# Moving three result stores behind the last mask load, and the final two to ScalarE's queue

**Profile.** How to read it: one execution, slowest core, us unless ns; L and a number is a source line. 1 busy time by engine, 2 the same in 40 slices (tenths; PEclk the granted TensorE clock), 3 DMA queues, 4 the chain that set the end, 5 groups by cost and what they waited for, 6 DMA issues and landing times.

```text
span 101.3 us, 1166 instructions
## 1 busy us (share of the span) xinstructions
PE 81.8 (81%) x454; PEld 34.3 (34%) x454; DVE 49.0 (48%) x68; ACT 36.6 (36%) x29; POOL 19.5 (19%) x19
## 2 busy tenths in 40 slices
PE   0179801999979899989989998999899898958670
PEld 0127701346423442343334324423433342314220
DVE  5032005002791695098249608932962687075541
ACT  1402310005970492078029405550907270514300
POOL 6068099005000310050013005000500310000000
PEclk9999995569999999999999999999999999999998
DMA  0999999999999999999999999999999999999921
GB/s 28 363 392 422 361 422 429 432 418 424 409 422 430 418 416 419 418 421 418 413 418 434 424 410 415 421 424 411 418 436 418 418 409 423 393 381 362 348 89 52
DMA packets 9675, 38.93 MB, mean 384 GB/s; under 512 B 1350, under 2 KB 2630, under 8 KB 6087
## 3 DMA queue, kind: packets, MB, share of 16 engines
q1 hardware_dynamic: 9136, 38.80, 94.5%
q10 hardware_dynamic: 534, 0.07, 0.4%
HBM read 36.77 MB, written 2.10 MB: 384 GB/s over the span
## 4 chain that ended last, share of the span: by engine, by line
DMA 35%; PE 32%; SPq 15%; DVE 12%; issue 2%; ACT 1%; ACTq 1%; DVEq 0%
DMA raw<-in_mask_Bx4096x_ik_dram 21%; DMA cw_in<-in_L_cond_weights_dram 14%; PE lin L386 13%; PE sg L393 12%; SPq L176 6%; SPq L147 5%; DVE raw L315 5%; SPq L151 4%; DVE xs L306 3%; PE mix L401 3%; PE misc L414 2%; DVE bd L322 1%; DVE wT L297 1%; ACT raw L237 1%; PE lin L393 1%
## 5 line engine op out<-in xcount | busy, mean ns | idle before, releaser
L386 PE MATMUL lin<-wT,xT 128*128 128x512 f32 x64 | 31.2, 633 | 5.2 <-DVE wT L297 5.2
L237 ACT ACTIVATE raw<-raw 128x2048 f32<-128x2048 int32 (+2 forms) x18 | 29.9, 1692 | 13.6 <-DMA raw<-in_mask_Bx4096x_ik_dram 13.6
L393 PE MATMUL sg<-raw,xT 128*32 128x512 f32 (+1 forms) x256 | 28.0, 569 | 1.8 <-DVE raw L315 1.2
L315 DVE TENSOR_SCALAR raw<-raw 128x2048 f32<-128x2048 int32 (+2 forms) x18 | 26.8, 1492 | 2.3 <-DMA raw<-in_mask_Bx4096x_ik_dram 2.3
L209 POOL TENSOR_TENSOR xs<-xs,bias_all 128x512 f32<-128x512 f32 x8 | 10.2, 1273 | 57.5 <-PE trp L376 57.5
L386 PEld LDWEIGHTS lin<-wT,xT 128*128 128x128 f32 x64 | 12.9, 204 | 21.5 <-issue 20.0
L234 ACT ACTIVATE xT<-trp 128x512 f32<-128x512 f32 x8 | 4.8, 597 | 36.3 <-PE trp L376 36.3
L306 DVE SCALAR_TENSOR_TENSOR xs<-sg,coeff_tok,xs 128x512 f32<-128x512 f32 (+1 forms) x8 | 5.7, 717 | 22.0 <-PE sg L393 22.0
L393 PEld LDWEIGHTS sg<-raw,xT 128*32 128x32 f32 x256 | 7.8, 109 | 21.3 <-issue 17.4
L401 PE MATMUL mix<-xs,bd 128*128 128x512 f32 (+1 forms) x16 | 8.4, 605 | 3.8 <-DVE xs L306 3.8
L302 DVE TENSOR_TENSOR xs<-lin,xs 128x512 f32<-128x512 f32 x8 | 5.5, 690 | 10.2 <-PE lin L386 10.2
(11 more groups left out here) (35 smaller groups left out, 22.6 us busy)
## 6 DMA issues: line engine op xcount, KB each, us to landing
raw<-in_mask_Bx4096x_ik_dram SPq DMA_DIRECT2D x31, 1024.0 KB, 22.4
xs<-in_x_dram SPq DMA_DIRECT2D x8, 256.0 KB, 22.3
out_dram<-xs SPq DMA_DIRECT2D x7, 256.0 KB, 8.6
w_in<-in_L_cond_W_dram SPq DMA_DIRECT2D x1, 1024.0 KB, 5.5
raw<-in_mask_Bx4096x_ik_dram SPq DMA_DIRECT2D x2, 512.0 KB, 16.5
out_dram<-xs SPq DMA_DIRECT2D x2, 128.0 KB, 1.7
cw_in<-in_L_cond_weights_dram ACTq DMA_DIRECT2D x1, 64.0 KB, 14.0
cond_row<-in_itok_B_dram ACTq DMA_DIRECT2D x1, 0.1 KB
```

The lines of the kernel that those rows point to most:

```text
L237: nc.scalar.activation(signs(first, n, t0, t1, lo, hi), raw[:, first:first + n, t0:t1, lo:hi], ACT.Copy, bias=-1.0, scale=2.0).then_inc(co ...
L315: nc.vector.tensor_scalar(signs(first, n, t0, t1, lo, hi), raw[:, first:first + n, t0:t1, lo:hi], 2.0, -1.0, ALU.mult, ALU.add).then_inc(c ...
L386: last = nc.tensor.matmul(lin[g % 2][:, :], xT[:, g % 2, t, :], wT[:, t, :], start=(t == 0), stop=(t == T - 1))
L393: last = nc.tensor.matmul(bank[S * b:S * b + S, 0:hi - lo], xT[:, g % 2, t, S * b:S * b + S], signs(slot(g, b), 1, t, t + 1, lo, hi).rearr ...
```

**Old kernel.**

| | before |
|---|---|
| median of 3 runs | 103.06 us (103.0 to 103.27) |
| profiled execution: time, span | 103.07 us, 101.3 us |
| TensorE matmuls busy | 81.8 us (81%) |
| DVE busy | 49.0 us (48%) |
| ScalarE busy | 36.6 us (36%) |
| moved by DMA | 38.93 MB, mean 384 GB/s |
| of that written | 2.10 MB |
| stores, issue to landing | 256 KB x7: median 8.6 us; 128 KB x2: 1.7 us |

**Reference program.**

```python
# x: (32, 32, 512) f32; mask: (32, 512, 512) int32; coeff: (32,); W: (512, 512); b: (512,)
# weights: (16, 32, 32); cond: (32,) int32
sign = (2 * mask - 1).astype(f32)
x = x + einsum('bsi,oi->bso', x, W) + b + einsum('bsi,bio->bso', x, sign) * coeff[:, None, None]
x = x + einsum('bct,bcd->bdt', x, weights[cond])
```

**Change tried.** The stores of groups 0, 1 and 2, which stood between the mask loads in SyncE's program, now stand behind the last mask load, ahead of those of groups 3 to 6, which already stood there. The two half stores of the last group are issued by ScalarE, behind its last convert, and so go through ScalarE's DMA queue. SyncE still waits for all nine stores at the end.

```diff
@@ -163,13 +163,10 @@
                     load_mask(g, b)
             for g in range(RING, LAST):
                 load_x(g + 1)
-                if g > RING:
-                    store(g - RING - 1)
 
                 sp.wait_ge(sg_done, g - RING + 1)
                 for b in range(BG):
                     load_mask(g, b)
-            store(LAST - RING - 1)
             sp.wait_ge(sg_done, LAST - RING + 1)
             k = slot(LAST, 0)
             for n in range(2):
@@ -179,12 +176,8 @@
             for n in range(2):
                 sp.dma_start(raw[:, k:k + BG, 3, n * HALF:(n + 1) * HALF], tail_v[:, :, 3, n * HALF:(n + 1) * HALF])\
                   .then_inc(tail3_landed[n], 16)
-            for g in range(LAST - RING, LAST):
+            for g in range(LAST):
                 store(g)
-            for n in range(2):
-                sp.wait_ge(y_ready, LAST + n + 1)
-                sp.dma_start(out_v[LAST, :, n * HALF:(n + 1) * HALF], xs[:, LAST, n * HALF:(n + 1) * HALF])\
-                  .then_inc(stored, 16)
             sp.wait_ge(stored, 16 * (G + 1))
 
         @block.gpsimd
@@ -254,6 +247,10 @@
             for n in range(2):
                 act.wait_ge(tail3_landed[n], 16)
                 convert(k, 1, 3, 4, n * HALF, (n + 1) * HALF)
+            for n in range(2):
+                act.wait_ge(y_ready, LAST + n + 1)
+                act.dma_start(out_v[LAST, :, n * HALF:(n + 1) * HALF], xs[:, LAST, n * HALF:(n + 1) * HALF])\
+                   .then_inc(stored, 16)
 
         @block.vector
         def _(dve):
```

**Predicted.** The prediction took the load stream to bound the kernel near its end; masks about 1.9 us earlier would let TensorE reach the last left half at 93.3, not 94.69, so 103.06 - 1.4 = about 101.7 us, range 101.2 to 102.5.

**After the run.**

| | before | after |
|---|---|---|
| median of 5 runs | 103.06 us (102.88 to 103.27) | 102.22 us (101.5 to 102.46) |
| ratio to before | | 0.99, interval 0.986 to 0.9941 |
| profiled execution: time, span | 103.07, 101.3 us | 101.83, 100.0 us |

The median is within the predicted range, and the runs scatter more than those of before. Measured once more, beside the experiments, it took 101.43 us against 102.97, a ratio of 0.985 (0.9829 to 0.9871). A run more than 1.5% above the fastest of its kernel counts as slow, and the ratios leave such runs out.

What follows compares the result with a forecast made beforehand.

Steps and rivals of the forecast that it cites:

- The step on the loads: SyncE's load stream: three 256 KB stores taken out, 0.62 us each at 420 GB/s, land the last masks about 1.9 us earlier.
- The step on TensorE: Groups 6 and 7: signed matmuls start 0.45 us earlier, left half of t = 3 at about 93.3, not 94.69; end moves 1.4 us.
- the sum: End of the kernel: 103.06 less the 1.4 us gained on TensorE's way to the left half, about 101.7 us.
- The step on the seven stores: Behind the last load: same total bytes, SyncE's queue empty around 96.5, before the right half's store at about 97.8.
- The prediction's other side: Kernel end: seven stores well below 348 GB/s delay the final store; about 103.5 us at 250 GB/s; chance of slower 0.04.

**Why the prediction was right, and what it left out.**

**The main cause.** The loads of the masks set the end before, and they were held up by three stores of 256 KB that stood between them. With only these three moved behind the last load, the kernel took 101.47 us, against 103.04 measured beside it. The whole change took 102.22 against 103.06 in its first measurement and 101.43 against 102.97 in its second. With only the two half stores issued by ScalarE it took 103.09 against 103.04. So the reordering is the whole gain, and the other queue neither gives nor costs anything that could be measured. The gain stops short of the 1.74 us by which the last mask came earlier, because TensorE's own work, with DVE's adds between, then sets the end.

**The step on the loads held.** The prediction gave 0.62 us to each store and 1.9 us to the three, from their bytes alone. The last mask's convert started 1.74 us earlier (95.15 to 93.41), 0.58 us to a store. It also said that SyncE's own waits for finished results at these stores cost nothing. No run took them away alone, but the views of SyncE's waits (in total, times, longest, in us) leave them little. The first line is of before, the second of after, and L151 is the line that issues the whole stores:

```profile
SPq L151 <- DVE xs L311: 1.2, 2, 0.9
SPq L151 <- DVE xs L308: 0.9, 1, 0.9
```

The wait of 0.9 us is in both, so 0.3 us is all that went, and the bytes account for more than the 1.74 us by themselves.

**The step on TensorE held, and was the one that mattered.** The prediction said that not all of this arrives, since TensorE works without a gap up to group 6, and it put the left half of the last piece at 93.3. It came at 93.42, and the trace after has no wait of TensorE for a mask between the first group's signed matmuls and there. "Without a gap" is not quite what the trace of before shows: TensorE waits 0.27 to 0.36 us for DVE's add ahead of the combine of each of the groups 0 to 5. These waits belong to the chain and stayed as they were, so they leave the sum untouched. The sum was 0.45 us at group 6 and about 0.97 in the last group. Counted from the first group's signed matmuls, the traces give 0.51 and 0.97, together 1.48 us. These matmuls started 0.21 us later in the profile after (30.28 for 30.07), which left 1.27 at the left half and 1.24 at the end (103.07 to 101.83).

Loading 2 MB less, so that the last mask came 4.6 us earlier still, brought 0.13 us. Three extra matmuls of 2.58 us in all made TensorE's way 2.57 us longer in the trace and raised the median by 2.2 us, from 101.43 to 103.65. One extra matmul of 0.86 us in the kernel before cost nothing (103.08 against 103.04), because there the waits for masks took up what reached them. The limit has passed from the loads to TensorE, with little room between them.

The profiled executions give the sum of the end, in us. "Group 0 signed" and "left half" are starts on TensorE, "last convert" is the start of ScalarE's last convert, and "time" is the execution's own.

| kernel | group 0 signed | left half, t = 3 | difference | last convert | time |
|---|---|---|---|---|---|
| before | 30.07 | 94.69 | 64.62 | 95.15 | 103.07 |
| before, half stores on ScalarE | 29.84 | 94.48 | 64.64 | 94.96 | 102.91 |
| before, one extra matmul | 29.72 | 94.64 | 64.92 | 95.14 | 103.00 |
| changed | 30.28 | 93.42 | 63.14 | 93.41 | 101.83 |
| changed, measured again | 30.58 | 93.73 | 63.15 | 93.45 | 102.13 |
| changed, half stores on SyncE | 30.20 | 93.36 | 63.16 | 93.42 | 101.73 |
| changed, 2 MB less of loads | 30.01 | 93.16 | 63.15 | 88.83 | 101.57 |
| changed, one extra matmul | 29.12 | 93.11 | 63.99 | 93.47 | 101.51 |
| changed, three extra matmuls | 30.62 | 96.34 | 65.72 | 93.55 | 104.74 |

From the left half to the end it is 8.4 us in every row (103.07 - 94.69 = 8.38, 101.83 - 93.42 = 8.41, 104.74 - 96.34 = 8.40). In the changed kernel the way to the left half is 63.15 us plus what was added on TensorE, wherever the masks are. In the kernel before it is whatever brings it to 94.5 to 94.7, the time of the masks, from starts that lie 0.35 us apart. In its first row that is 64.62 - 63.15 = 1.47 us more than TensorE needs, and this is what the change could bring at most in that execution, with TensorE's start where it was.

**The step on the seven stores held.** The prediction let SyncE's queue run empty at about 96.5, before the last half store. In the profile after, DMA is busy throughout 94 to 96 us, at 384 GB/s. It is busy for 0.40 of 96 to 98, and of the 0.29 MB moved there 0.13 MB are the first half store, so the seven stores were nearly done at 96. The last half store is issued at 97.9, by ScalarE in the changed kernel and by SyncE where only the three stores moved, and the span ends 2.0 to 2.1 us later, as before (99.2 to 101.3). The prediction's other side, that the seven stores run slowly (at 250 GB/s) and the final store lands late, did not occur. Issuing a half store took 0.33 us on SyncE and 0.36 to 0.38 on ScalarE, about the same, as was predicted.

**What the prediction left out is the scatter.** It moved the end by 1.4 us as though TensorE's chain always started at the same time. It was 0.84 us in the first measurement and 1.54 in the second, and 101.7 lies between the two results. No term of the sum stands for this, so that the first median fell inside the range, 0.28 us under its upper end, is in part luck. The ten runs of the changed kernel spread over 1.2 us (101.23 to 102.46). The kernel before spread over 0.4 us in its first five runs (102.88 to 103.27), and over 0.5 and 0.8 us in the 17 and the 23 runs measured beside the experiments. The five runs with only the three stores moved spread over 0.5 us, no more than those. In the profiled executions the start of group 0's signed matmuls follows the first linear part, which runs while the granted clock comes back from 1.2 to 2.4 GHz: it took 6.16 us in one and 6.42 us in the other, and the signed matmuls started 0.30 us apart (30.28 and 30.58), the left half 0.31 us, the ends 0.30 us (101.83 and 102.13). In the kernel with one extra matmul it took 5.08 us and its stream started at 29.12. Before the change such a difference ended in the wait for masks: in three profiles, one of them with an extra matmul, starts from 29.72 to 30.07 gave times from 102.91 to 103.07. Now it reaches the end, unless TensorE runs so early that the masks stop it from below. By an estimate their limit is about 103.05 - 1.74 = 101.3 us. It is rough: one run with an extra matmul took 100.92.

The Trainium skill, in "TensorE: Matmul & The Clock Gate", section "What's actually happening", says that the number of slow matmuls at the start of one and the same kernel varies from run to run. The two traces of the changed kernel agree: 6.16 and 6.42 us for the same first linear part.

The Trainium skill, in "DMA: Bandwidth & Descriptors", section "Issuing engines are not separate DMA queues", says that transfers started by different engines end up on the same 16 DMA engines, and that issuing from several saves only the issuing time. The run with the half stores alone on ScalarE agrees in so far as it gained nothing: 103.09 against 103.04 us.

**What stays open.** Of the changed kernel's ten runs the three with a mean granted clock of 0.98 or more took 101.23 to 101.43 us and the seven at 0.966 took 101.5 to 102.46, which fits. The kernel with only the three stores moved does not show it: its one run at 1.0 took 101.47, and its four at 0.966 took 101.21 to 101.73. With 2 MB less of loads, so without the limit of the masks, the two runs of higher clock (0.982 and 0.999) took 100.53 and 100.84 us, the four at 0.966 took 101.14 to 101.7. The direction is that of the explanation, but no trace of a run at a clock near 1.0 was taken. So how much the first linear part shortens there, what limits it then, and whether the clock makes up the whole of the scatter, isn't shown.

**What to carry to other kernels.**

Where the chain that ends last runs through a full load queue, look for stores of early results between the loads. Each store of 256 KB there cost the last load about 0.6 us. Behind the last load the same stores were free, because the compute that follows the last load (here 4.5 us from its landing at 93.4 to the last half store at 97.9) covered them. Before counting on the whole gain, add up the next engine's chain without its waits for the loads; the difference to the measured one (here 1.47 us) is the most that can come. And when the limit passes to an engine whose start varies from run to run, the scatter can grow: judge such a change by more runs than one would have needed before. Here two measurements of five runs each gave gains of 0.84 and 1.54 us.

**What the runs showed of the hardware.**

The moment of the clock's return can move the end by as much as the change does. Between the profile of the changed kernel with one extra matmul and the first one without it, the first linear part took 5.08 and 6.16 us, and the first signed matmuls started 1.16 us apart (29.12 and 30.28). Between the two profiles of the changed kernel itself it was 0.30 us. These windows of TensorE are from those two profiles, of 101.83 and then 102.13 us (the window, its length, TensorE busy and count, granted clock, DMA share, GB/s).

```profile
16.00:18.00 2.00, 0.61 (x1) 0.50 1.00 410
18.00:20.00 2.00, 2.00 (x3) 0.50 1.03 434
20.00:22.00 2.00, 2.00 (x4) 0.50 1.03 434
22.00:24.00 2.00, 2.00 (x11) 0.90 1.00 422
```

```profile
16.00:18.00 2.00, 0.56 (x1) 0.54 1.04 425
18.00:20.00 2.00, 2.00 (x3) 0.50 0.99 419
20.00:22.00 2.00, 2.00 (x4) 0.50 1.04 438
22.00:24.00 2.00, 2.00 (x7) 0.75 1.00 418
```

Before them TensorE had finished its transposes at about 12.5 us and waited for the transposed weights (wT) until 17.4 us, and in that wait the granted clock fell from 1.0 to 0.5, that is from 2.4 to 1.2 GHz. It came back between 22 and 24 us, later in the second profile (0.75 for 0.90 in that window), and the end came 0.30 us later with it.

Seven stores standing behind the loads in one queue, and two small ones in another, did not hinder each other measurably. The half stores landed 1.7 to 2.1 us after their issue on ScalarE's queue (medians of the two, in six profiles). On SyncE's it was 1.7 us before and 2.0 with the seven others ahead of them.
